# Splitting the preparation of an expert's weights into three pieces at three places of the expert's steps

## The chip, the cores and the metric

The kernel runs on one core of one Trainium2 chip. The metric is the device time of one execution in microseconds (us), and lower is better. A profile of one execution lists, for every engine of the core, each instruction with its start and its duration, and what ended the idle time before it. The engines are TensorE (PE; its weight loads are listed as PEld), VectorE (DVE), ScalarE (ACT), GpSimd (POOL) and SyncE (SP), which issues most of the transfers.

## The reference

The reference is one transformer block on x of 4 x 1024 tokens of 128 numbers: attention with 8 heads and a clipped relative bias, and then a mixture of experts with two experts per token.

```
x = x + layernorm(attention(layernorm(x)))
# the feed-forward part, on xf = layernorm(x), 4096 tokens
top-2 of softmax(rms(xf) @ router_w.T) over 8 experts; capacity 640 tokens each
xg   = xf[dispatch]                          # 8 x 640 x 128
gate = silu(xg @ rg[e])                      # rg: 8 x 128 x 512
up   = xg @ ru[e]                            # ru: 8 x 128 x 512
eout = (gate * up) @ rd[e]                   # rd: 8 x 512 x 128
routed = scatter-add of eout * weight
shared = (silu(xf @ sg) * (xf @ su)) @ sd    # sg, su: 128 x 1024, sd: 1024 x 128
x = x + layernorm(shared + routed)
```

## The kernel before

Every large product is made from three half-precision matmuls: each factor is split into a high half (the number cast to f16) and a low half (the rest), and `split_product` (L1447 to L1449) adds hi·hi, hi·lo and lo·hi in PSUM. So every operand of a product, weights too, needs a cast on ScalarE (`copy`, L1001, or `scaled`, L1004) and a difference on VectorE.

The work runs in stages: attention in eight groups of heads, with side work woven in; the shared feed-forward for batches 0 and 1 (`shared`, 16 steps each); the eight experts; the shared feed-forward for batches 2 and 3, together with the sum of the parts and the last layernorm.

An expert has 640 rows and eight steps (STEPS = 8): four column blocks of 128 hidden units by two halves of 320 rows. A step is a gate product and an up product on TensorE (`gate_up`, into the banks psS[0] and psS[1], two of each in turn), the silu on ScalarE (`gates`, L1192), the product of silu and up on VectorE (`hidden`, L1988), the cast of that product on ScalarE (`expert_hidden_hi`, recorded at L1001) and its low half on VectorE (`expert_hidden_lo`, L1978, called the difference below). The product of a step waits until the difference of two steps before is finished, because they share a buffer (`utR`), and the gate or up product of a step waits until the silu or the product of two steps before has read its bank. An expert's rows are loaded from DRAM, transposed on TensorE (`rows_T`, L1515), cast on ScalarE (`rows_hi`, L1001, 128x640) and split on VectorE (`rows_lo`, L1971, called the rows' difference below, with a small copy, L1972). The down projection of an expert (`expert_down`, 60 matmuls) needs all its differences; its result is copied by ScalarE (`store_out`, L1004 with 128x640) and scattered to DRAM by GpSimd (L947).

There is no planner in this stage: every engine's order is written out by hand, and engines meet in semaphores. TensorE's order for expert e is: steps 3 to 5, the transposes for expert e+1, steps 6 and 7, steps 0 to 2 of expert e+1 (`begin`, AHEAD = 3), the down projection of e. Ahead of step 0, `begin` waits for the rows' low half and the gate and up weights:

```
pe.wait_ge(s_eTl, e + 1)
pe.wait_ge(s_ewl, e + 1)
gate_up(e, par, range(AHEAD))
```

ScalarE and VectorE follow the same steps. Their weight work lies at the end of such a cycle: behind step 2 of expert e+1 they prepare gate and up of expert e+2 in one instruction of 1024 columns and down of expert e+1 in one of 512 (`gate_up_weights`, `down_weights`; casts recorded at L1004, splits at L1953). Buffers are double (`par`). For experts 0 and 1 this is done in the shared stage of batch 1, at the steps SPLIT_AT = (8, 10, 14). SyncE loads the weights of expert e+2 (`load_weights`, L717 and L718) when both splits of expert e are done, behind the load of its rows (L722).

In the rows of the trace, buffers that are views of other buffers bear the other's name: the expert's weights are `Q`, its rows, silu and product `K`, its hidden halves `probs`, and psM and psO `psX`.

Of the kernel before, what the change touches and what calls it, by code (L numbers as in the profile page):

```python
# [14 lines left out]
P = 128  # L15
# [14 lines left out]
WSCALE, HSCALE = 64.0, 16.0  # L30
# [7 lines left out]
IR, IS = 512, 1024  # L38
# [260 lines left out]
def hold(eng, passed):  # L299

    eng.sem_inc(passed, 1)
# [33 lines left out]
def sandwich_kernel(nc, x, W_qk, W_v, W_out, b_out, conv, router_w, rg, ru, rd, sg, su, sd, out):  # L335
    with ExitStack() as ctx:
# [6 lines left out]
        def sem(name):  # L343
            return ctx.enter_context(nc.semaphore(name))
# [114 lines left out]
        ew_st = Q1f[:, 0:2 * EW].rearrange("p (a w) -> p a w", a=2)  # L459
# [3 lines left out]
        ew_hi = Q2[:, :, :].rearrange("p h n -> p (h n)")[:, 0:2 * EW].rearrange("p (a w) -> p a w", a=2)  # L463
# [92 lines left out]
        s_h = sem("hidden_ready")  # L556
        s_dn = sem("shared_down_ready")
        s_shc = sem("shared_copied")
        s_ew = [sem(f"expert_weights_loaded{i}") for i in range(2)]
        s_exg = [sem(f"expert_rows_loaded{i}") for i in range(2)]  # L560
        s_ewh = sem("expert_weights_hi_ready")
        s_ewl = sem("expert_weights_lo_ready")
# [10 lines left out]
        s_edh = sem("expert_down_weights_hi_ready")  # L573
# [38 lines left out]
        def _(sp):  # L612
# [98 lines left out]
                first(2 * i + 4, at_even, SIDE_EVEN, i + 1)  # L711
            max_rows(N_GROUPS - 1, 1, AT_7, SIDE_7, 1, 1)

            def load_weights(e, par):
                one = lambda w: w[bass.ds(e, 1)].rearrange("a p i -> (a p) i")
                for k, w in enumerate((rg, ru)):
                    sp.dma_start(ew_st[:, par, k * IR:(k + 1) * IR], one(w)).then_inc(s_ew[par], 16)  # L717
                sp.dma_start(ew_st[:, par, 2 * IR:].rearrange("p (c d) -> p c d", c=CR),  # L718
                             rd[bass.ds(e, 1)].rearrange("a (c p) d -> (a p) c d", p=P)).then_inc(s_ew[par], 16)

            def load_rows(e, par):
                sp.dma_start(xg[:, par, :, :],  # L722
                             xg_t[bass.ds(e, 1)].rearrange("a p s d -> (a p) s d")).then_inc(s_exg[par], 16)
# [1 line left out]

            sp.wait_ge(s_sc, N_GROUPS * UNITS)
            for par in range(2):
                load_weights(par, par)
            sp.wait_ge(s_scat, SCAT * B)
            for par in range(2):  # L730
                load_rows(par, par)
            with sp.Fori(0, E // 2 - 1) as i:
                for par in range(2):
                    sp.wait_ge(s_eT, 2 * i + par + 1)
                    hold(sp, s_spass)
                    sp.wait_ge(s_dstl, 2 * i + par + 1)
                    hold(sp, s_spass)
                    load_rows(2 * i + 2 + par, par)
                    sp.wait_ge(s_ewl, 2 * i + par + 1)
                    hold(sp, s_spass)  # L740
                    sp.wait_ge(s_edl, 2 * i + par + 1)
                    hold(sp, s_spass)
                    load_weights(2 * i + 2 + par, par)

            sp.wait_ge(s_eofree, E + 2)
            for n in range(NH * B):
# [252 lines left out]
        def _(act):  # L999
# [3 lines left out]
            def scaled(dst, src, by):  # L1003
                return nc.scalar.activation(dst, src, ACT.Copy, scale=by)  # L1004
# [148 lines left out]
            for i, use in enumerate(END):  # L1153
                b, k = END_AT[use[2:]]
                end_hooks[b].setdefault(k, []).append(lambda i=i, use=use: side_use(AT_END, i, use[1:], None, B - 1))
            def weights(e, i, par, cols, hi_ready):

                act.wait_ge(s_ew[par], 48 * i + 48)
                scaled(ew_hi[:, par, cols], ew_st[:, par, cols], WSCALE).then_inc(hi_ready, 1)

            def gate_up_weights(e, i, par):
                weights(e, i, par, GATE_UP, s_ewh)

            def down_weights(e, i, par):
                weights(e, i, par, DOWN, s_edh)


            end_hooks[1].setdefault(STORE_AT, []).append(lambda: store_sums(0, 0))
            end_hooks[1].setdefault(CS + STORE_AT, []).append(lambda: store_sums(0, 1))
            for k, split in zip(SPLIT_AT, (lambda: gate_up_weights(0, 0, 0), lambda: gate_up_weights(1, 0, 1),  # L1170
                                           lambda: down_weights(0, 0, 0))):
                end_hooks[1].setdefault(k, []).append(split)
            for b in range(2):
                shared(b, end_hooks[b])
# [11 lines left out]
            def gates(e, par, steps):  # L1186
                for j in steps:
                    begun = j >= 1 or not (isinstance(e, int) and e == 0)
                    act.wait_ge(s_ega, e * STEPS + j + 1)
                    if j >= 2 or not (isinstance(e, int) and e == 0):  # L1190
                        act.wait_ge(s_eut, e * STEPS + j - 1)
                    nc.scalar.activation(thR[:, j % 2, :], psS[0][:, (j % 2) * HALF:(j % 2) * HALF + CAP // 2], ACT.Silu,  # L1192
                                         scale=1.0 / WSCALE).then_inc(s_eth, 1)

                    if j >= 1:
                        expert_hidden_hi(e, par, j - 1)
                    elif begun:
                        expert_hidden_hi(e - 1, 1 - par, STEPS - 1)
# [5 lines left out]
                       1.0 / (WSCALE * HSCALE)).then_inc(s_ec, 1)  # L1204

            def expert(e, i, par, more, ahead):
                gates(e, par, range(AHEAD, 6))
                if more:
                    rows_hi(e + 1, 1 - par)
                gates(e, par, range(6, STEPS))  # L1210
                if more:
                    gates(e + 1, 1 - par, range(AHEAD))
                    if ahead:
                        act.wait_ge(s_egu, e * STEPS + STEPS)
                        gate_up_weights(e + 2, i + 1, par)
                    down_weights(e + 1, i + par, 1 - par)
                    store_out(e, par)
                else:
                    expert_hidden_hi(e, par, STEPS - 1)
# [5 lines left out]
            with act.Fori(0, E // 2 - 1) as i:  # L1225
                for par in range(2):
                    expert(2 * i + par, i, par, True, True)
# [32 lines left out]
        def _(pe):  # L1260
# [239 lines left out]
            for i, use in enumerate(END):  # L1500
                b, k = END_AT[use[2:]]
# [30 lines left out]

            def begin(e, par):
                pe.wait_ge(s_eTl, e + 1)
                pe.wait_ge(s_ewl, e + 1)
                gate_up(e, par, range(AHEAD))

# [35 lines left out]
        def _(dve):  # L1573
            v = nc.vector
            c = Chain(dve, s_dve)
# [367 lines left out]
            for i, use in enumerate(END):  # L1943
                b, k = END_AT[use[2:]]
                end_hooks[b].setdefault(k, []).append(
                    lambda i=i, use=use: side_use(AT_END, i, use[1:], None, (N_GROUPS - 1, 1), B - 1))
            for stage in ("y", "x1", "xf"):
                b, k = END_AT["ln", stage]
                end_hooks[b].setdefault(k, []).append(lambda stage=stage: last_ln(AT_END, END, stage, 1))
            def weights(e, par, cols, hi_ready, ready):  # L1950

                dve.wait_ge(hi_ready, e + 1)
                v.scalar_tensor_tensor(ew_lo[:, par, cols], ew_st[:, par, cols], WSCALE, ew_hi[:, par, cols], ALU.mult,  # L1953
                                       ALU.subtract).then_inc(ready, 1)

            def gate_up_weights(e, par):
                weights(e, par, GATE_UP, s_ewh, s_ewl)

            def down_weights(e, par):
                weights(e, par, DOWN, s_edh, s_edl)  # L1960

            for k, split in zip(SPLIT_AT, (lambda: gate_up_weights(0, 0), lambda: gate_up_weights(1, 1),
                                           lambda: down_weights(0, 0))):
                end_hooks[1].setdefault(k, []).append(split)
            for b in range(2):
                shared(b, end_hooks[b])
# [14 lines left out]
            def hidden(e, par, steps):  # L1981
                for j in steps:
                    cols = slice((j % 2) * HALF, (j % 2) * HALF + CAP // 2)
                    dve.wait_ge(s_eth, e * STEPS + j + 1)
                    dve.wait_ge(s_egu, e * STEPS + j + 1)
                    if j >= 2 or not (isinstance(e, int) and e == 0):
                        dve.wait_ge(s_eh, e * STEPS + j - 1)
                    v.scalar_tensor_tensor(utR[:, j % 2, :], thR[:, j % 2, :], HSCALE / WSCALE, psS[1][:, cols],  # L1988
                                           ALU.mult, ALU.mult).then_inc(s_eut, 1)

                    if j >= 1:
                        expert_hidden_lo(e, par, j - 1)
                    elif not (isinstance(e, int) and e == 0):
                        expert_hidden_lo(e - 1, 1 - par, STEPS - 1)

            def expert(e, par, more, ahead):
                hidden(e, par, range(AHEAD, 6))
                if more:
                    rows_lo(e + 1, 1 - par)
                hidden(e, par, range(6, STEPS))  # L2000
                if more:
                    hidden(e + 1, 1 - par, range(AHEAD))
                    if ahead:
                        gate_up_weights(e + 2, par)
                    down_weights(e + 1, 1 - par)
                else:
                    expert_hidden_lo(e, par, STEPS - 1)

# [73 lines left out]
STEPS = 2 * CR  # L2082
AHEAD = 3
SCAT = 16 * 2 * T
assert SLOTS % (P * T) == 0
Y_TILES = 2 * B * N * D // P // N
GATE_UP, DOWN = slice(0, 2 * IR), slice(2 * IR, 3 * IR)
DOWN_AT, SUMS_AT = 2, 5
DOWN_STEPS = range(2, CS)
DOWN_TO = tuple(round(TH * CS * i / len(DOWN_STEPS)) for i in range(len(DOWN_STEPS) + 1))  # L2090
# [3 lines left out]
SPLIT_AT = (8, 10, 14)  # L2094
# [35 lines left out]
```

## Time and profile before

| | us |
|---|---|
| median of 3 runs | 937.86 (937.05 to 938.76) |
| the profiled execution, its own time | 937.76 |
| the span of the profile, from the first to the last instruction | 936.0 |
| TensorE busy | 840.2 (90%) |
| VectorE busy | 678.5 (72%) |
| ScalarE busy | 591.9 (63%) |
| GpSimd busy | 271.2 (29%) |

The expert stage lies between 740 and 836 us of the span. Busy shares are means over stages with different limits, so what a change in one stage is worth has to be read from that stage: from its order of instructions and from what ends the idle times. Busy time of TensorE is modelled and overlaps from one matmul to the next, so its idle times are read from the starts.

### The profile page before, as it was taken

To read this page: it belongs to the slowest core of one execution; us is meant where nothing else is said; L and a number is where in the kernel's file an instruction comes from. 1 tells how busy PE (TensorE), PEld (TensorE's weight loads), DVE (VectorE), ACT (ScalarE), POOL (GpSimd) and SP (SyncE) were. 2 spreads that over 40 slices of the span, in tenths; PEclk is the share of its full clock that TensorE was granted. 3 is DMA by queue.
4 is the path that set the end of the run, shared out by engine and by line. 5 is a ranking of instruction groups with operands and counts; after the bars stand their busy time and mean duration, and the time that the engine had idled before them with its cause. 6 is when DMAs were issued, how large, how long until landed. Compare 5 with 4: busy or idle time off the path is not lost.

```text
span 936.0 us, 17655 instructions
## 1 busy us (share of the span) xinstructions
PE 840.2 (90%) x6275; PEld 417.3 (45%) x6275; DVE 678.5 (72%) x1624; ACT 591.9 (63%) x866; POOL 271.2 (29%) x276
## 2 busy tenths in 40 slices
PE   4469799999999999999899999999879999998773
PEld 2124244335434434534343443444446677764433
DVE  7678776676687677588578758762577778876994
ACT  6976447856765775684676667546545677767651
POOL 7130241001322043150215133025233024444773
PEclk9789999999999999999999999999989999999997
DMA  6420740040040041013004004000201123304311
GB/s 183 111 96 1 190 129 23 2 91 2 1 113 1 2 99 39 2 32 82 4 7 117 1 2 112 3 5 13 70 5 34 51 79 116 106 29 119 99 35 35
DMA packets 55051, 52.38 MB, mean 56 GB/s; under 512 B 5833, under 2 KB 41552, under 8 KB 54970
## 3 DMA queue, kind: packets, MB, share of 16 engines
q1 hardware_dynamic: 51642, 46.59, 18.6%
q0 software_dynamic: 3328, 4.73, 1.6%
q8 instruction: 49, 0.80, 0.4%
q14 instruction: 32, 0.26, 0.1%
HBM read 20.72 MB, written 16.02 MB: 39 GB/s over the span
## 4 chain that ended last, share of the span: by engine, by line
PE 67%; DVE 15%; ACT 6%; issue 5%; DMA 2%; POOL 2%; SPq 1%; DVEq 0%; ACTq 0%; POOLq 0%
PE psX L1370 12%; PE psX L1321 11%; PE psS L1396 10%; PE psS L1397 10%; DVE mxh L1711 3%; PE psS L1447 3%; DVE probs L1925 3%; PE psS L1448 2%; PE psS L1449 2%; PE psS L1399 2%; PE psX L1447 2%; PE psX L1449 2%; PE psX L1448 2%; DVE V L1934 2%; PE psX L1324 1%
## 5 line engine op out<-in xcount | busy, mean ns | idle before, releaser
L1711 DVE TENSOR_REDUCE mxh<-psX 128x1 f32<-128x512 f32 x496 | 325.0, 687 | 109.6 <-PE psX L1324 68.4
L1057 ACT ACTIVATE probs<-psS 128x1024 f32<-128x1024 f32 x256 | 260.1, 1024 | 179.6 <-PE psS L1399 130.7
L1396 PE MATMUL psS<-Q,K 128*128 128x512 f16 x512 | 194.2, 379 | 3.2 <-issue 2.3
L1397 PE MATMUL psS<-Q,K 128*128 128x512 f16 x512 | 194.1, 379 | 0.0
L1321 PE MATMUL psX<-K,Q 128*128 128x512 f16 x496 | 180.7, 385 | 10.9 <-DVE mxh L1711 6.9
L1370 PE MATMUL psX<-probs,V 128*32 128x512 f32 x1024 | 137.2, 608 | 0.1
L1321 PEld LDWEIGHTS psX<-K,Q 128*128 128x128 f16 x496 | 46.3, 98 | 118.4 <-issue 63.2
L1399 PEld LDWEIGHTS psS<-devS,both_of 128*128 128x128 f16 x576 | 56.0, 97 | 68.3
L775 POOL TENSOR_TENSOR rstd<-vare,mhalf 128x4 f32<-128x4 f32 (+1 forms) x27 | 36.0, 1335 | 165.2 <-DVE vare L1594 153.5
L1396 PEld LDWEIGHTS psS<-Q,K 128*128 128x128 f16 x512 | 50.3, 98 | 60.7 <-ACT probs L1057 14.1
L860 POOL MEMSET Q<- 1x2048 f16 x12 | 21.6, 1798 | 183.8 <-PE psX L1292 183.5
L1399 PE MATMUL psS<-devS,both_of 128*128 128x84 f16 (+2 forms) x576 | 71.3, 197 | 0.0
L947 POOL DMA_INDIRECT y_dram<-K,dst_of x40 | 41.0, 1025 | 91.7 <-ACT K L1004 81.9
L1447 PE MATMUL psS<-xT,sw_hi 128*128 128x512 f16 x128 | 50.5, 395 | 18.5 <-DVE V L1934 14.2
L1324 PE MATMUL psX<-devM,flip 128*128 128x148 f16 x308 | 66.0, 214 | 0.0
L1934 DVE SCALAR_TENSOR_TENSOR V<-V,psS 128x512 f32<-128x512 f32 x64 | 43.6, 685 | 27.9 <-PE psS L1449 14.8
L1397 PEld LDWEIGHTS psS<-Q,K 128*128 128x128 f16 x512 | 49.9, 97 | 23.4
L1001 ACT ACTIVATE probs<-V 128x512 f16<-128x512 f32 x64 | 40.1, 626 | 26.9 <-DVE V L1934 26.6
L1139 ACT ACTIVATE V<-psS 128x512 f32<-128x512 f32 x64 | 37.5, 590 | 23.8 <-PE psS L1449 23.6
L889 POOL DMA_INDIRECT xg_dram<-xfw,slot x48 | 47.1, 982 | 18.3 <-issue 13.8
L1001 ACT ACTIVATE pair_hi<-psX 128x512 f16<-128x512 f32 x59 | 35.2, 596 | 27.2 <-PE psX L1292 27.0
L1925 DVE TENSOR_TENSOR probs<-V,probs 128x512 f16<-128x512 f32 x64 | 51.2, 801 | 0.6
(255 smaller groups left out, 1617.4 us busy)
## 6 DMA issues: line engine op xcount, KB each, us to landing
xs<-in_L_attn_x_dram SPq DMA_DIRECT2D x8, 512.0 KB, 5.0
Q<-Q SPq DMA_DIRECT2D x16, 256.0 KB, 4.1
K<-K SPq DMA_DIRECT2D x16, 256.0 KB, 4.5
Q<-QL SPq DMA_DIRECT2D x16, 256.0 KB, 4.8
K<-KL SPq DMA_DIRECT2D x16, 256.0 KB, 5.1
y_dram<-xfw SPq DMA_DIRECT2D x8, 512.0 KB, 6.3
xg_dram<-xfw SPq DMA_DIRECT2D x5, 528.0 KB, 5.6
K<-xg_dram SPq DMA_DIRECT2D x8, 330.0 KB, 3.0
```

The lines of the kernel that those rows point to most:

```text
L1001: return nc.scalar.activation(dst, src, ACT.Copy)
L1057: nc.scalar.activation(probs[:, u % 8, :], psS[u % 2][:], ACT.Exp, scale=SCALE).then_inc(s_exp, 1)
L1321: last = mm(dst, Q1[:, hd, qt * P:(qt + 1) * P], K1[:, hd, h * HALF:(h + 1) * HALF], start=True, stop=not pieces)
L1324: last = mm(dst[:, a:z], flip[:], devM[:, hd, c:c + z - a], start=False, stop=True)
L1370: last = mm(psO[32 * g:32 * g + 32, 0:HALF], V[:, hg, t, g, :], probs[:, slot, (g % 2) * HALF:(g % 2 + 1) * HALF], start=(t == 0), stop=(t ...
L1396: mm(o, K1[:, hd, kt], Q1[:, hd, cols], start=True, stop=False)
L1397: last = mm(o, K2[:, hd, kt], Q2[:, hd, cols], start=False, stop=not pieces)
L1399: last = mm(o[:, x:z], both_of[of][:], devS[:, hd, c:c + z - x], start=False, stop=j == len(pieces) - 1)
L1447: mm(o, l_hi, r_hi, start=start, stop=False)
L1711: v.tensor_reduce(mxh[:, a, g * TH + qt % TH, h:h + 1], src, AX_X, ALU.max).then_inc(free, 1)
L1925: v.tensor_tensor(hS[:, hf, c, 1, :], ut[:, kk % 2, :], hS[:, hf, c, 0, :], ALU.subtract).then_inc(s_h, 1)
L1934: v.scalar_tensor_tensor(ut[:, k % 2, :], th[:, k % 2, :], HSCALE / WSCALE, psS[1][:, (k % 2) * HALF:(k % 2 + 1) * HALF], ALU.mult, ALU.mu ...
```

## The change

The weights of an expert are no longer prepared as gate with up and down, but as three pieces of 512 columns: gate, up, down. The gate piece of expert e+2 stays behind step 2 of expert e+1. The up piece of expert e+1 is moved to the middle of expert e, between step 4 and step 5, ahead of the rows' cast and difference; the down piece of expert e is moved behind step 6 of expert e itself. SyncE loads gate and up when the up split is done, and down when the down split is done, with semaphores of their own. TensorE waits for gate and up weights with two semaphores in place of one. In the shared stage the three hooks now hold gate 0, up 0 and gate 1 in place of gate and up 0, gate and up 1, down 0. The core of the diff follows, in the order SyncE, ScalarE, TensorE, VectorE.

```diff
-            def load_weights(e, par):
-                one = lambda w: w[bass.ds(e, 1)].rearrange("a p i -> (a p) i")
+            def load_gate_up(e, par):
                 for k, w in enumerate((rg, ru)):
-                    sp.dma_start(ew_st[:, par, k * IR:(k + 1) * IR], one(w)).then_inc(s_ew[par], 16)
+                    sp.dma_start(ew_st[:, par, k * IR:(k + 1) * IR],
+                                 w[bass.ds(e, 1)].rearrange("a p i -> (a p) i")).then_inc(s_ew[par], 16)
+
+            def load_down(e, par):
                 sp.dma_start(ew_st[:, par, 2 * IR:].rearrange("p (c d) -> p c d", c=CR),
-                             rd[bass.ds(e, 1)].rearrange("a (c p) d -> (a p) c d", p=P)).then_inc(s_ew[par], 16)
+                             rd[bass.ds(e, 1)].rearrange("a (c p) d -> (a p) c d", p=P)).then_inc(s_ewd[par], 16)
...
                     load_rows(2 * i + 2 + par, par)
                     sp.wait_ge(s_ewl, 2 * i + par + 1)
                     hold(sp, s_spass)
+                    load_gate_up(2 * i + 2 + par, par)
                     sp.wait_ge(s_edl, 2 * i + par + 1)
                     hold(sp, s_spass)
-                    load_weights(2 * i + 2 + par, par)
+                    load_down(2 * i + 2 + par, par)
...
+            def gate_weights(i, par):
+
+                act.wait_ge(s_ew[par], 32 * i + 32)
+                scaled(ew_hi[:, par, GATE], ew_st[:, par, GATE], WSCALE).then_inc(s_egh, 1)
+
+            def up_weights(i, par):
+
+                act.wait_ge(s_ew[par], 32 * i + 32)
+                scaled(ew_hi[:, par, UP], ew_st[:, par, UP], WSCALE).then_inc(s_ewh, 1)
+
+            def down_weights(i, par):
+
+                act.wait_ge(s_ewd[par], 16 * i + 16)
+                scaled(ew_hi[:, par, DOWN], ew_st[:, par, DOWN], WSCALE).then_inc(s_edh, 1)
...
             def expert(e, i, par, more, ahead):
-                gates(e, par, range(AHEAD, 6))
+                gates(e, par, range(AHEAD, 5))
+                if more:
+                    up_weights(i + par, 1 - par)
+                gates(e, par, range(5, 6))
                 if more:
                     rows_hi(e + 1, 1 - par)
-                gates(e, par, range(6, STEPS))
+                gates(e, par, range(6, 7))
+                down_weights(i, par)
+                gates(e, par, range(7, STEPS))
                 if more:
                     gates(e + 1, 1 - par, range(AHEAD))
                     if ahead:
                         act.wait_ge(s_egu, e * STEPS + STEPS)
-                        gate_up_weights(e + 2, i + 1, par)
-                    down_weights(e + 1, i + par, 1 - par)
+                        gate_weights(i + 1, par)
                     store_out(e, par)
...
                 pe.wait_ge(s_eTl, e + 1)
+                pe.wait_ge(s_egl, e + 1)
                 pe.wait_ge(s_ewl, e + 1)
...
-            for k, split in zip(SPLIT_AT, (lambda: gate_up_weights(0, 0), lambda: gate_up_weights(1, 1),
-                                           lambda: down_weights(0, 0))):
+            for k, split in zip(SPLIT_AT, (lambda: gate_weights(0, 0), lambda: up_weights(0, 0), lambda: gate_weights(1, 1))):
...
             def expert(e, par, more, ahead):
-                hidden(e, par, range(AHEAD, 6))
+                hidden(e, par, range(AHEAD, 5))
+                if more:
+                    up_weights(e + 1, 1 - par)
+                hidden(e, par, range(5, 6))
                 if more:
                     rows_lo(e + 1, 1 - par)
-                hidden(e, par, range(6, STEPS))
+                hidden(e, par, range(6, 7))
+                down_weights(e, par)
+                hidden(e, par, range(7, STEPS))
                 if more:
                     hidden(e + 1, 1 - par, range(AHEAD))
                     if ahead:
-                        gate_up_weights(e + 2, par)
-                    down_weights(e + 1, 1 - par)
+                        gate_weights(e + 2, par)
```

## Rows read from the trace of the kernel before

**Rows 1.** Stretch: us, busy us of PE, PEld, DVE, ACT, POOL; granted clock; DMA.

```profile
762.97:774.14 11.17, 10.87 (x115) 8.23 (x114) 9.66 (x21) 8.90 (x21) 5.13 (x5) 1.00 0.43 133
774.14:785.42 11.28, 10.87 (x115) 8.24 (x114) 9.68 (x21) 8.88 (x21) 5.07 (x5) 1.00 0.38 111
```

**Rows 2.** Waits of TensorE, 740 to 840 us: total, times, longest.

```profile
PEld psS L1447 <- DVE K L1988: 5.1, 17, 0.4
...
PE psS L1447 <- DVE K L1971: 3.8, 8, 1.7
```

**Rows 3.** The chain that ended last, in one cycle: start, duration, what.

```profile
763.57 0.44 ACT K L1192
...
764.03 0.41 DVE K L1988
...
766.89 0.83 DVE K L1971
...
767.84 0.31 PE psS L1447
```

**Rows 4.** VectorE's instructions in order of time: start, duration.

```profile
766.48 0.48 DVE L1978 TENSOR_TENSOR probs<-K,probs 128x320 f16<-128x320 f32 x1
...
767.69 0.48 DVE L1988 SCALAR_TENSOR_TENSOR K<-K,psS 128x320 f32<-128x320 f32 x1
768.09 0.48 DVE L1978 TENSOR_TENSOR probs<-K,probs 128x320 f16<-128x320 f32 x1
768.70 0.49 DVE L1988 SCALAR_TENSOR_TENSOR K<-K,psS 128x320 f32<-128x320 f32 x1
...
772.62 1.83 DVE L1953 SCALAR_TENSOR_TENSOR Q<-Q 128x1024 f16<-128x1024 f32 x2
775.29 0.49 DVE L1988 SCALAR_TENSOR_TENSOR K<-K,psS 128x320 f32<-128x320 f32 x1 [0.84 <-ACT K L1192]
```

**Rows 5.** ScalarE's instructions in order of time, the same cycle.

```profile
765.01 0.44 ACT L1192 ACTIVATE K<-psS 128x320 f32<-128x320 f32 x1
...
765.96 0.70 ACT L1001 ACTIVATE K<-psX 128x640 f16<-128x640 f32 x1
...
771.55 1.56 ACT L1004 ACTIVATE Q<-Q 128x1024 f16<-128x1024 f32 x2
774.14 0.70 ACT L1004 ACTIVATE K<-psX 128x640 f32<-128x640 f32 x1 [1.03 <-PE psX L1449]
```

**Rows 6.** TensorE's weight loads that had to wait, the same cycle.

```profile
769.25 0.10 PEld L1447 LDWEIGHTS psS<-K,Q 128*128 128x128 f16 x1 [0.35 <-DVE K L1988]
...
770.17 0.10 PEld L1447 LDWEIGHTS psS<-K,Q 128*128 128x128 f16 x1 [0.26 <-DVE K L1988]
```

**Rows 7.** All engines in order of time, end of the shared stage.

```profile
737.79 0.62 ACT L1004 ACTIVATE Q<-Q 128x512 f16<-128x512 f32 x1
...
738.08 0.69 DVE L1925 TENSOR_TENSOR probs<-V,probs 128x512 f16<-128x512 f32 x1
...
738.69 0.69 DVE L1953 SCALAR_TENSOR_TENSOR Q<-Q 128x512 f16<-128x512 f32 x1
...
739.78 0.69 DVE L1934 SCALAR_TENSOR_TENSOR V<-V,psS 128x512 f32<-128x512 f32 x1 [0.41 <-PE psS L1449]
```

**Rows 8.** Waits of TensorE from 720 to 743 us.

```profile
PE psS L1447 <- DVE K L1971: 1.7, 1, 1.7
```

**Rows 9.** VectorE, then TensorE's weight loads, behind the eighth expert.

```profile
837.06 1.29 DVE L1934 SCALAR_TENSOR_TENSOR V<-V,psS 128x512 f32<-128x512 f32 x2
...
837.80 0.10 PEld L1447 LDWEIGHTS psS<-xT,sw_hi 128*128 128x128 f16 x1 [0.39 <-DVE V L1934]
```

**Rows 10.** The chain that ended last, from 826 us on.

```profile
846.37 0.60 ACT K L1004
```

**Rows 11.** SyncE's transfers in order of time; the page's issues.

```profile
763.52 0.33 SPq L717 DMA_DIRECT2D Q<-in_L_ffn_rg_dram  x1
...
K<-xg_dram SPq DMA_DIRECT2D x8, 330.0 KB, 3.0
```

More of the change, by code:

```diff
@@ L558, in sandwich_kernel @@
         s_shc = sem("shared_copied")
-        s_ew = [sem(f"expert_weights_loaded{i}") for i in range(2)]
+        s_ew = [sem(f"expert_gate_up_loaded{i}") for i in range(2)]
+        s_ewd = [sem(f"expert_down_loaded{i}") for i in range(2)]
+        s_egh = sem("expert_gate_weights_hi_ready")
+        s_egl = sem("expert_gate_weights_ready")
         s_exg = [sem(f"expert_rows_loaded{i}") for i in range(2)]
@@ L727, in _ @@
             for par in range(2):
-                load_weights(par, par)
+                load_gate_up(par, par)
+                load_down(par, par)
             sp.wait_ge(s_scat, SCAT * B)
@@ L1155, in _ @@
                 end_hooks[b].setdefault(k, []).append(lambda i=i, use=use: side_use(AT_END, i, use[1:], None, B - 1))
[L1156 to L1165, printed above, removed]
+            def gate_weights(i, par):
[7 more added lines that the diff above has]
+                scaled(ew_hi[:, par, DOWN], ew_st[:, par, DOWN], WSCALE).then_inc(s_edh, 1)
             end_hooks[1].setdefault(STORE_AT, []).append(lambda: store_sums(0, 0))
             end_hooks[1].setdefault(CS + STORE_AT, []).append(lambda: store_sums(0, 1))
-            for k, split in zip(SPLIT_AT, (lambda: gate_up_weights(0, 0, 0), lambda: gate_up_weights(1, 0, 1),
-                                           lambda: down_weights(0, 0, 0))):
+            for k, split in zip(SPLIT_AT, (lambda: gate_weights(0, 0), lambda: up_weights(0, 0), lambda: gate_weights(0, 1))):
                 end_hooks[1].setdefault(k, []).append(split)
@@ L1954, in weights, with gate_weights, up_weights @@
                                        ALU.subtract).then_inc(ready, 1)
-            def gate_up_weights(e, par):
-                weights(e, par, GATE_UP, s_ewh, s_ewl)
+            def gate_weights(e, par):
+                weights(e, par, GATE, s_egh, s_egl)
+            def up_weights(e, par):
+                weights(e, par, UP, s_ewh, s_ewl)
             def down_weights(e, par):
                 weights(e, par, DOWN, s_edh, s_edl)
-            for k, split in zip(SPLIT_AT, (lambda: gate_up_weights(0, 0), lambda: gate_up_weights(1, 1),
-                                           lambda: down_weights(0, 0))):
+            for k, split in zip(SPLIT_AT, (lambda: gate_weights(0, 0), lambda: up_weights(0, 0), lambda: gate_weights(1, 1))):
                 end_hooks[1].setdefault(k, []).append(split)
@@ L2086 @@
 Y_TILES = 2 * B * N * D // P // N
-GATE_UP, DOWN = slice(0, 2 * IR), slice(2 * IR, 3 * IR)
+GATE, UP, DOWN = slice(0, IR), slice(IR, 2 * IR), slice(2 * IR, 3 * IR)
 DOWN_AT, SUMS_AT = 2, 5
```

## The prediction

> **What bounds the kernel now.** The change touches only the expert stage, so I read the trace by stage and not by the shares of the whole span. First the stretches of one expert each (from one store of an expert's output by ScalarE to the next) [rows 1]: the time is 11.17 and 11.28 us in turn, TensorE is busy for 10.87 of it, its clock is granted in full (1.00, the 2.4 GHz level), VectorE has 9.7 us of work and ScalarE 8.9. So TensorE bounds the cycle, with a few tenths lost to waits. Next, who makes it wait [rows 2]: almost only VectorE. L1988 is the product of silu and up, L1971 the low half of the next expert's transposed rows. Last, the chain of waits through one cycle [rows 3] and the engines' own order [rows 4, 5], which say why.
>
> The cycle has two halves. In the first, TensorE runs the first three gate-and-up steps of the next expert and then the down projection of the present one. ScalarE and VectorE do the weight casts and splits there, and both have time left: ScalarE idles 1.03 us before it can store the expert's output, because it waits for the last matmul of the down projection, and VectorE idles 0.84 us until ScalarE's silu of step 3 comes [rows 4, 5]. In the second half the chain is ScalarE's silu at 763.57, VectorE's first product at 764.03, three products and differences one after the other, the rows' difference (L1971) at 766.89, and then TensorE's first matmul of the next expert at 767.84 [rows 3]. After that TensorE still waits for the product of step 7, until 769.25, and for the next expert's first product, until 770.17 [rows 6]. Here VectorE is the path, and TensorE's end of the down projection, which releases the next cycle, moves with it.
>
> **The change part by part.** *At the end of a cycle* ScalarE's two casts (1.56 us) and VectorE's two splits (1.83 us) become one cast and one split of 512 columns. What is removed lies before the idle 1.03 and 0.84 us [rows 4, 5], and what ends those idle times is TensorE's down projection and the silu behind it. So this removal gives nothing; it makes two idle times longer.
>
> *In the middle* of an expert two splits of 512 columns are put in: the next expert's up weights ahead of the rows' difference, and this expert's down weights ahead of the product of step 7. One such split takes 0.69 us and its cast 0.62 us in the trace, where they have the same shape in the shared stage [rows 7]. What does an inserted split cost on VectorE? A difference and the product behind it start 0.61 us apart (768.09 to 768.70), because that product waits until the difference is finished. An instruction that waits for nothing starts 0.40 us after one of these two (767.69 to 768.09; the rows' difference 766.48 to 766.89), and the one behind a 0.69 us instruction starts 0.60 us after it (the difference at 738.08, then the split at 738.69) [rows 3, 4, 7]. With the split between them the product therefore starts 0.40 + 0.60 = 1.00 us after the difference, not 0.61: 0.39 us more. A part of the split falls into a gap that exists already. That sort of filling is in the trace too: with the rows' difference between them, difference and product are 1.21 us apart (766.48 to 767.69), its 0.82 less its overlap, plus the small copy behind it. Bounds of the price: 0 if some other gap took all of it, and 0.62 if ScalarE's cast and not VectorE's split set the time. I take 0.39.
>
> The rows show that the next instruction starts before the former one ends (0.60 us behind one of 0.69) [rows 7]. The Trainium skill (VectorE: DVE Perf Modes, "The DRAIN you can't avoid") says that the next operation isn't started until the pipe of the one before is empty. By that rule the split would cost 0.69 + 0.49 - 0.61 = 0.57 us and the sum below would be some 2.7 us larger, 946.6, close to the case of the casts below; these rows speak against it for instructions that wait for nothing.
>
> Does ScalarE keep up? Its order gets a cast ahead of the silu of step 5 (765.01). That silu moves by some 0.45 us and the rows' high half (765.96, 0.70 us long, so done at 766.66) by some 0.2, to 766.9 [rows 5]. The rows' difference needs it at 766.89 + 0.39 = 767.28, so VectorE stays the later one. The second cast stands ahead of the silu of step 7, which VectorE needs 0.78 us later than now. So the two casts cost nothing by themselves; without this cover the price is the 0.62 above.
>
> Now TensorE. Its first matmul of the next expert waits for the rows' difference: 0.39 us later. The second half of the next expert's step 1 waits for the product of step 7, which now has two splits ahead of it: 0.78 us later. The first product of the next expert follows it on VectorE, again 0.78, and so does the down projection, whose matmuls run back to back. TensorE waits at all three places already [rows 6], so the delay has no slack to go into. Its end releases ScalarE's store and the next cycle. Cost of a cycle: 0.78 us. TensorE also gets one more wait, for a semaphore that is long set. Between the end of the rows' difference (766.89 + 0.83) and the matmul (767.84) lie 0.12 us now [rows 3], with three waits to pass; a released single wait leaves about 0.06 (the product from 768.70, 0.49 long, to 769.25) [rows 4, 6], so I put 0.04 us on one more. On ScalarE and VectorE the added waits are passed while the engine works.
>
> There are seven passages from one expert to the next: 7 x (0.78 + 0.04) = 5.74 us. The eighth expert has no rows' difference behind it and gets only its down split, ahead of the product of step 7. That product stands in front of the first products of the shared stage (837.06), for which TensorE waits (until 837.80) [rows 9]: 0.39 us more.
>
> *The shared stage ahead of the experts.* Three splits are put at the same three steps, two of them 512 instead of 1024 columns wide. In this stretch TensorE's only wait for another engine is the 1.7 us for the first rows' difference [rows 8], and the third split ends within an idle time of VectorE [rows 7]. So nothing is gained or lost. The missing splits (up of expert 1, down of expert 0) are those that expert 0 now does inside, and they are counted in its passage.
>
> *Loads.* The transfers are the same. SyncE asks for gate and up of an expert before the split of the down weights of the one two before, and for the down weights behind it; the load of rows behind that wait comes perhaps 2 us later than now. Today gate and up are asked for at 763.52 and cast from 771.55 on [rows 5, 11]; with the change more than a whole cycle lies between, and rows are loaded two experts ahead. So nothing waits. If that cover were gone, a cast would wait out a load: 3.0 us is what the load of rows, 330 KB, takes to land [rows 11], and the weights are 256 KB each. GpSimd's scatter of an expert's output only follows ScalarE's store.
>
> *The end.* The last output store is on the chain (846.37) [rows 10], and scatter, reload and sums follow it, so the delay reaches the end in full.
>
> Sum: 5.74 + 0.39 = 6.1 us on the profiled execution's 937.76, which is 943.9. That execution lies 0.1 us from the median of the three runs (937.86), so no correction is needed. I call a difference under 0.2%, 1.9 us, no change: that is about what a measurement of this kernel tells.
>
> **The rivals.** *Only one of the two insertions counts*: the delay of the down split is swallowed where TensorE's own order is late too. Then 7 x (0.39 + 0.04) = 3.0, so 940.8. Against it: TensorE's waits at 769.25 and 770.17 [rows 6].
>
> *The casts decide*: if ScalarE is the later one at both places, each insertion costs its 0.62 us: 7 x (1.24 + 0.04) + 0.62 = 9.6, so 947.4. For it: only some 0.4 us lie between the end of the rows' high half and its use. Against it: the working above.
>
> *Hidden anyway*: VectorE has more gaps than I see, and only the added wait is left, 0.3 us: 938.1. Against it: the 0.61 us distance is the whole gap there is at each place.
>
> *Faster*: the casts and splits at the end of a cycle hold up the next one. Then VectorE would start the cycle 1.83 - 0.69 = 1.14 us sooner and pay 0.78 in the middle, so 7 x -0.36 + 0.39 = -2.1, which gives 935.6. It decides only if VectorE's idle time before the first product were nil; it is 0.84 us [rows 4]. The Trainium skill (Perfetto Trace Analysis, "Optimizing Scalar/DVE Operations") says that breaking up instructions may let work finish sooner where these engines aren't saturated but make others wait, which is the case here; the rule fits the removal but not the places of insertion.
>
> That the change doesn't do what it says is excluded by the diff: the order on both engines is written out by hand.
>
> **How the numbers follow.** Forecast, 943.9 (by itself 943.0 to 945.0): 0.62. One insertion counts, 940.8: 0.14. Casts decide, 947.4: 0.10. Hidden, 938.1: 0.08. Faster, 935.6: 0.06. Slower than 939.7 therefore has 0.86, within 0.2% 0.08, faster 0.06. The range leaves out the last two and reaches from below the one-insertion case to the cast case: 940.4 to 947.4.
>
> **What would show each step.** In the new trace: cycles of 11.95 to 12.1 us; TensorE's wait for the rows' difference near 0.4 us longer than now; the rows' difference 0.39 us later after the cycle's first product, and the product of step 7 0.78; idle times before the store and before the first product some 0.9 and 1.1 us longer; no idle time that ends with a load. The prediction is wrong if the cycle stays near 11.2, if the silu of step 5 or the rows' high half ends the idle time of VectorE in the middle, or if the clock falls in the longer waits (it was granted in full through the present ones [rows 1]).

## The result and the profile after

The changed kernel takes 942.82 us (median of 5 runs, 942.72 to 944.74), the kernel before 938.0 beside it (5 runs, 937.05 to 939.54). The medians lie 4.8 us apart; the ratio that is estimated from the runs is 1.006, with a 95% interval of 1.0049 to 1.0072, or 4.6 to 6.8 us more. The profiled execution took 942.72 us, with a span of 941.0.

First the stretches, from one store of an expert's output to the next, in the changed kernel: us, busy us of PE, PEld, DVE, ACT and POOL, granted clock, DMA.

```profile
763.64:775.57 11.93, 10.90 (x115) 8.15 (x114) 9.45 (x21) 8.79 (x22) 5.93 (x5) 1.00 0.38 115
775.57:787.60 12.03, 11.00 (x115) 8.16 (x114) 9.47 (x21) 8.85 (x21) 5.58 (x5) 1.00 0.35 112
```

The cycle has grown by 0.76 and 0.75 us [rows 1], at an unchanged clock, and VectorE and ScalarE have no more busy time than before. So the work isn't larger; its order is worse. VectorE's order in one cycle shows where (start, duration; lines of the changed kernel: L2005 is the product, L1995 the difference, L1968 the split of weights, L1988 the rows' difference):

```profile
764.70 0.49 DVE L2005 SCALAR_TENSOR_TENSOR K<-K,psS 128x320 f32<-128x320 f32 x1 [2.04 <-ACT K L1202]
...
766.13 0.49 DVE L1995 TENSOR_TENSOR probs<-K,probs 128x320 f16<-128x320 f32 x1
766.53 0.69 DVE L1968 SCALAR_TENSOR_TENSOR Q<-Q 128x512 f16<-128x512 f32 x1
767.13 0.48 DVE L2005 SCALAR_TENSOR_TENSOR K<-K,psS 128x320 f32<-128x320 f32 x1
...
767.93 0.82 DVE L1988 TENSOR_TENSOR K<-psX,K 128x640 f16<-128x640 f32 x1
...
769.13 0.49 DVE L1995 TENSOR_TENSOR probs<-K,probs 128x320 f16<-128x320 f32 x1
769.53 0.69 DVE L1968 SCALAR_TENSOR_TENSOR Q<-Q 128x512 f16<-128x512 f32 x1
770.14 0.48 DVE L2005 SCALAR_TENSOR_TENSOR K<-K,psS 128x320 f32<-128x320 f32 x1
...
773.91 0.68 DVE L1968 SCALAR_TENSOR_TENSOR Q<-Q 128x512 f16<-128x512 f32 x1
776.72 0.49 DVE L2005 SCALAR_TENSOR_TENSOR K<-K,psS 128x320 f32<-128x320 f32 x1 [2.13 <-ACT K L1202]
```

Counted from the first product of the cycle, the rows' difference starts at 3.23 us (767.93 - 764.70) where it was 2.86 (766.89 - 764.03), and the product of step 7 at 5.44 where it was 4.67 [rows 3, 4]. Difference and product stand 1.00 us apart with a split between them (766.13 to 767.13), 0.61 without [rows 4]: an inserted split costs 0.39. At the end of the cycle one split is left, and VectorE's idle time has grown from 0.84 to 2.13 us.

ScalarE in the same cycle (L1011 with 128x512 is a cast of weights, with 128x640 the store; L1202 the silu; L1008 with 128x640 the rows' high half):

```profile
765.60 0.63 ACT L1011 ACTIVATE Q<-Q 128x512 f16<-128x512 f32 x1
766.12 0.44 ACT L1202 ACTIVATE K<-psS 128x320 f32<-128x320 f32 x1
...
766.80 0.71 ACT L1008 ACTIVATE K<-psX 128x640 f16<-128x640 f32 x1
...
772.98 0.61 ACT L1011 ACTIVATE Q<-Q 128x512 f16<-128x512 f32 x1
775.57 0.70 ACT L1011 ACTIVATE K<-psX 128x640 f32<-128x640 f32 x1 [1.98 <-PE psX L1463]
```

The rows' high half is done at 767.51, ahead of the rows' difference at 767.93. ScalarE's idle time before the store has grown from 1.03 [rows 5] to 1.98 us, and what ends it is still TensorE. TensorE's weight loads that had to wait, in that cycle:

```profile
768.88 0.10 PEld L1461 LDWEIGHTS psS<-K,Q 128*128 128x128 f16 x1 [0.96 <-issue]
...
770.67 0.10 PEld L1461 LDWEIGHTS psS<-K,Q 128*128 128x128 f16 x1 [0.73 <-DVE K L2005]
771.59 0.10 PEld L1461 LDWEIGHTS psS<-K,Q 128*128 128x128 f16 x1 [0.26 <-DVE K L2005]
```

These answer to [rows 6]: the wait for the product of step 7 was 0.35 us and is 0.73, that for the next expert's first product is 0.26 in both. The 0.96 before step 0 is the wait for the rows' difference, though the profile calls it issue: 768.88 is 0.13 after the end of the rows' difference (767.93 + 0.82), and the matmul that goes with this load is put down to that difference. The matmul in the changed kernel, and then the same one before:

```profile
768.89 0.31 PE L1461 MATMUL psS<-K,Q 128*128 128x320 f16 x1 [0.63 <-DVE K L1988]
...
767.84 0.31 PE L1447 MATMUL psS<-K,Q 128*128 128x320 f16 x1 [0.29 <-DVE K L1971]
```

TensorE's idle time here has grown by 0.34 us.

The last store of the expert stage in the chain that ended last, which answers to [rows 10]:

```profile
851.95 0.60 ACT K L1011
```

It comes 5.58 us later than before. The span is only 5.0 us longer, as the part behind the store's start took 89.05 us where it had taken 89.63 (936.0 - 846.37); GpSimd's wait there for the first reload of the expert outputs is 5.46 against 6.05 us, which is as much less. In the profiled runs of the kernels below this part takes 89.13 to 89.73 us, but for e5_after_four with 90.69, where GpSimd also waits 7.25 us for ScalarE at a place where the others wait 5.66. Without the wait for the reload it is 83.55 to 83.64 us in all kernels but e5, before and after too. Neither wait follows what was changed in the expert stage, so I count them as no part of the change.

### The profile page after: what moved, and what is told of

The parts are those of the page before. It is cut to its first block, busy times and chain, and to the rows that moved or that the text cites. A ratio compares the mean times of both kernels' runs of the same rounds, so it can differ in the third digit from the quotient of the medians.

```text
span 941.0 us, 17676 instructions
## 1 busy us (share of the span) xinstructions
PE 842.4 (90%) x6275; PEld 416.7 (44%) x6275; DVE 677.0 (72%) x1632; ACT 591.1 (63%) x874; POOL 275.1 (29%) x276
## 4 chain that ended last, share of the span: by engine, by line
PE 66%; DVE 16%; ACT 6%; issue 6%; DMA 2%; POOL 2%; SPq 1%; DVEq 0%; ACTq 0%; POOLq 0%
PE psX L1384 12%; PE psX L1335 11%; PE psS L1410 10%; PE psS L1411 10%; DVE mxh L1726 3%; DVE probs L1940 3%; PE psS L1461 2%; PE psS L1463 2%; PE psS L1462 2%; PE psS L1413 2%; PE psX L1461 2%; PE psX L1463 2%; PE psX L1462 2%; DVE V L1949 2%; DVE K L2005 1%
## 5 line engine op out<-in xcount | busy, mean ns | idle before, releaser
L1064 ACT ACTIVATE probs<-psS 128x1024 f32<-128x1024 f32 x256 | 260.2, 1024 | 180.6 <-PE psS L1413 131.1
L954 POOL DMA_INDIRECT y_dram<-K,dst_of x40 | 44.9, 1124 | 93.4 <-ACT K L1011 83.7
L1008 ACT ACTIVATE probs<-V 128x512 f16<-128x512 f32 x64 | 40.1, 627 | 27.0 <-DVE V L1949 26.8
L1008 ACT ACTIVATE pair_hi<-psX 128x512 f16<-128x512 f32 x59 | 35.2, 596 | 27.2 <-PE psX L1306 27.0
```

The source lines that it names most:

```text
L1008: return nc.scalar.activation(dst, src, ACT.Copy)
L1064: nc.scalar.activation(probs[:, u % 8, :], psS[u % 2][:], ACT.Exp, scale=SCALE).then_inc(s_exp, 1)
```

## The experiments

The theory: VectorE's order of products and differences is what TensorE waits for in the second half of a cycle, and a split put into that order costs its 0.60 us less the gap that it fills. The rivals: ScalarE's casts pay; cutting the work into three pieces, with more waits and another order of loads, pays; only one of the two places counts.

The table has, for each kernel, the mean cycle from ScalarE's store of the first expert to that of the seventh (six cycles), the starts of the rows' difference and of the product of step 7 counted from the first product of one cycle, and the ratio to the kernel before. (Two cycles in turn differ by some hundredths; in e6 by 0.1, where the other cycle has 2.67 and 4.28.)

| kernel | cycle | rows' difference | product of step 7 | ratio, 95% interval |
|---|---|---|---|---|
| before | 11.24 | 2.86 | 4.67 | 1 |
| changed | 11.99 | 3.23 | 5.44 | 1.006 (1.0049 to 1.0072) |
| e1_up_only | 11.61 | 3.23 | 5.05 | 1.0029 (1.0016 to 1.0042) |
| e2_down_only | 11.61 | 2.85 | 5.05 | 1.0037 (1.0023 to 1.0051) |
| e3_three_at_end | 11.24 | 2.85 | 4.67 | 0.9994 (0.9983 to 1.0005) |
| e4_casts_at_end | 11.99 | 3.24 | 5.44 | 1.0065 (1.0047 to 1.0084) |
| e8_up_behind_rows | 12.22 | 2.86 | 5.66 | 1.0077 (1.0059 to 1.0096) |
| e5_after_four | 11.64 | 3.01 | 5.21 | 1.0022 (1.0010 to 1.0033) |
| e6_before_four | 10.70 | 2.58 | 4.18 | 0.9949 (0.9934 to 0.9964) |
| e7_four_and_store | 10.73 | | | 0.9951 (0.9934 to 0.9968) |

**One place alone.** In e1 the down piece is prepared at the end of a cycle again, in e2 the up piece (VectorE shown, against the changed kernel; ScalarE has the same order, and the first experts' pieces are done in the shared stage). First e1:

```diff
                 hidden(e, par, range(6, 7))
-                down_weights(e, par)
                 hidden(e, par, range(7, STEPS))
...
                         gate_weights(e + 2, par)
+                    down_weights(e + 1, 1 - par)
```

> Only the up piece stays in the middle of an expert; the down piece is back at the end of a cycle. If VectorE's order pays 0.38 us for every inserted split, the cycle is 0.38 us longer than before, seven times: 2.7 us more than before (ratio 1.003), and the rows' difference starts 0.38 us later after the first product of the cycle. If only the down piece mattered (the later product ends last anyway), the time is that of before, within 0.5 us; if the up piece alone set the price, it is the whole 5.3 us.

And e2:

```diff
                 hidden(e, par, range(AHEAD, 5))
-                if more:
-                    up_weights(e + 1, 1 - par)
                 hidden(e, par, range(5, 6))
...
                         gate_weights(e + 2, par)
+                        up_weights(e + 2, par)
```

> Only the down piece stays in the middle, ahead of the product of step 7; the up piece is back at the end of a cycle. If every inserted split costs VectorE 0.38 us, seven cycles and the eighth expert give 8 x 0.38 = 3.0 us more than before (ratio 1.003). TensorE's wait for the rows' difference is as before (0.45 us between the matmuls), that for the product of step 7 longer by 0.38. If the delay of the up piece hides that of the down piece or the other way round, the two runs of one piece don't add up to the change.

Both cycles are 11.61 us, 0.37 more than before, and the two ratios add up to 1.0066, as large as the change within the intervals. So both places count, each with the same price. In e1 the rows' difference is as late as in the changed kernel (3.23), in e2 as early as before (2.85), and the cycle is the same: what it follows is the product of step 7, at 5.05 in both. VectorE in e2, with the split behind the difference of step 5:

```profile
765.42 0.49 DVE L2006 SCALAR_TENSOR_TENSOR K<-K,psS 128x320 f32<-128x320 f32 x1 [1.44 <-ACT K L1203]
...
768.27 0.82 DVE L1989 TENSOR_TENSOR K<-psX,K 128x640 f16<-128x640 f32 x1
...
769.47 0.48 DVE L1996 TENSOR_TENSOR probs<-K,probs 128x320 f16<-128x320 f32 x1
769.87 0.68 DVE L1968 SCALAR_TENSOR_TENSOR Q<-Q 128x512 f16<-128x512 f32 x1
770.47 0.48 DVE L2006 SCALAR_TENSOR_TENSOR K<-K,psS 128x320 f32<-128x320 f32 x1
```

**Three pieces, but all at the end.** VectorE of e3 against the changed kernel; ScalarE likewise.

```diff
-                if more:
-                    up_weights(e + 1, 1 - par)
                 hidden(e, par, range(5, 6))
...
-                down_weights(e, par)
                 hidden(e, par, range(7, STEPS))
...
                         gate_weights(e + 2, par)
+                        up_weights(e + 2, par)
+                    down_weights(e + 1, 1 - par)
```

> Three pieces with the semaphores and loads of the changed kernel, but all three at the end of a cycle, in the idle time of both engines. If only the place costs, the time is that of before within 0.5 us (ratio 0.9995 to 1.0005), with the cycle at 11.2 us. If cutting the work into more pieces, the added semaphores or the other order of loads cost, it stays up to 5.3 us above before.

The cycle is that of before to the hundredth, and the ratio holds 1 in its interval. Three splits of 512 columns there take 1.89 us where two had taken 1.83 [rows 4], and an idle time of 0.93 us is left over, as VectorE's order in e3 shows:

```profile
772.78 1.89 DVE L1968 SCALAR_TENSOR_TENSOR Q<-Q 128x512 f16<-128x512 f32 x3
775.59 0.49 DVE L2006 SCALAR_TENSOR_TENSOR K<-K,psS 128x320 f32<-128x320 f32 x1 [0.93 <-ACT K L1203]
```

So neither the cutting nor the semaphores nor TensorE's added wait nor the loads cost anything that shows. The place does.

**The casts back to the end.** ScalarE of e4 against the changed kernel; VectorE's order is unchanged.

```diff
                 gates(e, par, range(AHEAD, 5))
-                if more:
-                    up_weights(i + par, 1 - par)
                 gates(e, par, range(5, 6))
...
-                down_weights(i, par)
                 gates(e, par, range(7, STEPS))
...
                         gate_weights(i + 1, par)
+                        up_weights(i + 1, par)
+                    down_weights(i + par, 1 - par)
                     store_out(e, par)
```

> VectorE's splits stay in the middle as in the changed kernel; all ScalarE casts go back to the end of a cycle. If VectorE's splits pay, the time is that of the changed kernel, 5.3 us above before (ratio 1.0057), cycle 11.95 us. If ScalarE's casts pay, it falls to that of before, cycle 11.2 us.

Cycle and starts are those of the changed kernel: the casts in the middle cost nothing, and the splits pay all. ScalarE's casts and store at the end of one of these cycles:

```profile
774.33 1.65 ACT L1011 ACTIVATE Q<-Q 128x512 f16<-128x512 f32 x3
776.93 0.70 ACT L1011 ACTIVATE K<-psX 128x640 f32<-128x640 f32 x1 [0.94 <-PE psX L1463]
```

**The up split at a place without a gap.** VectorE of e8 against the changed kernel.

```diff
-                if more:
-                    up_weights(e + 1, 1 - par)
                 hidden(e, par, range(5, 6))
                 if more:
                     rows_lo(e + 1, 1 - par)
+                    up_weights(e + 1, 1 - par)
```

> The changed kernel with VectorE's up split one place later, behind the rows' difference, where no gap is left to fall into (the rows' difference fills it). If the price of a split is its 0.60 us less the gap that it fills, the cycle is 0.21 us longer than that of the changed kernel, 7 x 0.21 = 1.5 us, although the rows' difference comes as early as before: ratio to before 1.007 to 1.008. If what costs is the delay of the rows' difference, the time falls back by half, to 1.003.

The cycle is 12.22 us, 0.23 more than that of the changed kernel, although the rows' difference comes as early as before (VectorE's order in e8):

```profile
763.73 0.49 DVE L2005 SCALAR_TENSOR_TENSOR K<-K,psS 128x320 f32<-128x320 f32 x1 [2.04 <-ACT K L1202]
...
766.59 0.82 DVE L1988 TENSOR_TENSOR K<-psX,K 128x640 f16<-128x640 f32 x1
767.32 0.16 DVE L1989 TENSOR_SCALAR dst_of<-K 128x5 f32 x1
767.39 0.68 DVE L1968 SCALAR_TENSOR_TENSOR Q<-Q 128x512 f16<-128x512 f32 x1
767.99 0.48 DVE L2005 SCALAR_TENSOR_TENSOR K<-K,psS 128x320 f32<-128x320 f32 x1
```

Here the split has the full price, 0.60 us (767.39 to 767.99): the rows' difference already fills the gap behind the difference of step 4. In e2, where the up split stands at the end, the cycle is 0.61 us shorter (11.61). The measured ratio of 1.0077 lies where the gap theory put it, though its interval overlaps that of the change; the cycles tell them apart. One thing more has changed in e8: TensorE's first matmul of the next expert now waits for the up split itself, as these weights are the last thing ready.

```profile
768.32 0.31 PE L1461 MATMUL psS<-K,Q 128*128 128x320 f16 x1 [1.06 <-DVE Q L1968]
```

It starts 4.59 us after the first product of its cycle, against 4.19 in the changed kernel (768.89 - 764.70), so 0.40 us later. The cycle has grown by 0.23 only, as the product of step 7 has (5.44 to 5.66). So here too it is the product of step 7 that the cycle follows, and not the start of the next expert on TensorE.

**The gap taken away.** The product of a step waits for the difference of two steps before because of its two buffers. With four, it waits for the difference of four steps before (at step 3, of three before), and the traces show no gap for it any more. The same edit is made in the changed kernel (e5) and in the kernel before (e6); the casts and differences of the product take their buffer by j % 4 too.

```diff
-        utR = K2f[:, CAP:2 * CAP].rearrange("p (a s) -> p a s", a=2)
+        utR = K2f[:, 4 * CAP:6 * CAP].rearrange("p (a s) -> p a s", a=4)
...
-                    if j >= 2 or not (isinstance(e, int) and e == 0):
-                        dve.wait_ge(s_eh, e * STEPS + j - 1)
-                    v.scalar_tensor_tensor(utR[:, j % 2, :], thR[:, j % 2, :], HSCALE / WSCALE, psS[1][:, cols],
+                    if j >= AHEAD or not (isinstance(e, int) and e == 0):
+                        dve.wait_ge(s_eh, e * STEPS + j - (2 if j == AHEAD else 3))
+                    v.scalar_tensor_tensor(utR[:, j % 4, :], thR[:, j % 2, :], HSCALE / WSCALE, psS[1][:, cols],
```

> The changed kernel with four buffers for the product in place of two, so that a product need not wait for the difference two steps before: the gap of 0.21 us between difference and product is gone, and an inserted split has no gap to fall into. If VectorE's order is the path, it saves 0.21 us where no split or rows' difference stands between, some 0.45 us of a cycle, so 3 us of the 5.3 lost: ratio to the kernel before 1.002. If the path is not VectorE's order (ScalarE, loads), the time stays at 1.006.

> The kernel before with the same four buffers. If VectorE's chain of products and differences is what TensorE waits for, the rows' difference comes 0.2 and the product of step 7 0.4 us earlier in a cycle, and the cycle falls from 11.2 to about 10.7 us: 3.5 to 4 us less than before (ratio 0.996). If TensorE or ScalarE bounds it, no change.

The changed kernel's cycle falls by 0.35 us, of the 0.45 that was expected, and its ratio to 1.0022. Of this 0.23 us lie ahead of the product of step 7 (5.44 to 5.21) and 0.12 behind it, where the next expert's first product follows after 0.80 us (768.70 to 769.50) and not after 0.92 (770.14 to 771.06). The kernel before gains more, 0.54 us a cycle: 932.92 us against 937.19 beside it. In its trace TensorE has no wait left for the product of step 7 or for the next expert's first product, product and difference are 0.40 us apart throughout, and the cycle is 10.7 us with TensorE busy for 10.59. The stretch of one cycle of e6, with the columns of [rows 1]:

```profile
773.21:783.91 10.70, 10.59 (x115) 8.41 (x114) 9.23 (x21) 8.98 (x20) 5.11 (x5) 1.00 0.37 117
```

VectorE's order in that cycle:

```profile
774.36 0.49 DVE L1988 SCALAR_TENSOR_TENSOR K<-K,psS 128x320 f32<-128x320 f32 x1 [1.11 <-ACT K L1192]
...
776.94 0.82 DVE L1971 TENSOR_TENSOR K<-psX,K 128x640 f16<-128x640 f32 x1
777.68 0.16 DVE L1972 TENSOR_SCALAR dst_of<-K 128x5 f32 x1
777.75 0.48 DVE L1988 SCALAR_TENSOR_TENSOR K<-K,psS 128x320 f32<-128x320 f32 x1
778.14 0.48 DVE L1978 TENSOR_TENSOR probs<-K,probs 128x320 f16<-128x320 f32 x1
778.54 0.48 DVE L1988 SCALAR_TENSOR_TENSOR K<-K,psS 128x320 f32<-128x320 f32 x1
```

It beats both kernels, and it shows in the other direction what the change had touched: this order of VectorE. What is left of TensorE's waits in this cycle is the one for the rows' difference:

```profile
777.50 0.30 PE L1449 MATMUL psS<-K,Q 128*128 128x320 f16 x1
...
777.90 0.10 PEld L1447 LDWEIGHTS psS<-K,Q 128*128 128x128 f16 x1 [0.44 <-issue]
777.91 0.31 PE L1447 MATMUL psS<-K,Q 128*128 128x320 f16 x1
```

Two matmuls stand 0.41 us apart here, where the others of these steps follow after 0.14, and the second comes 0.15 after the rows' difference ends (776.94 + 0.82); the profile calls this wait issue again. So some 0.27 us of a cycle are still lost. The rows' difference in turn no longer waits for VectorE's order alone: in the cycle before, VectorE idles 0.18 us ahead of it (at 766.25) until ScalarE's cast of the rows is done. With four buffers the mean cycle is also no longer the start of the product of step 7 plus 6.56 us: it is 11.64 - 5.21 = 6.43 in e5, where TensorE waits for that product but not for the next expert's first, and 10.70 - 4.18 = 6.52 in e6, where it waits for neither.

**And the store behind the silu.** ScalarE of e7 against e6.

```diff
-                gates(e, par, range(AHEAD, 6))
+                gates(e, par, range(AHEAD, AHEAD + 1))
+                if par == 1:
+                    store_out(e - 1, 0)
+                gates(e, par, range(AHEAD + 1, 6))
...
-                    store_out(e, par)
+                    if par == 1:
+                        store_out(e, par)
```

> The kernel before with four buffers, and for the even experts ScalarE's store of the output behind the silu of the next expert's step 3, which starts VectorE's chain. Where the store holds up that silu, the chain starts 0.25 us earlier in four of seven cycles: up to 1 us less than with the four buffers alone (ratio to before 0.995). If after the four buffers TensorE alone sets the cycle, nothing is gained beyond them.

Nothing is gained beyond the four buffers (933.13 and 932.92 us, overlapping intervals); the mean cycle is 10.73 us. This doesn't show that TensorE alone sets the cycle, as the store only holds up the next silu in place of the first. VectorE's second product of such a cycle in e7:

```profile
764.76 0.49 DVE L1992 SCALAR_TENSOR_TENSOR K<-K,psS 128x320 f32<-128x320 f32 x1 [0.39 <-ACT K L1192]
```

It starts 1.28 us after the first product (763.48), against 0.81 in e6 (763.58 to 764.39). Whether a store that holds up neither silu would gain anything stays open.

## Why the prediction was right, and where it was off

The range of 940.4 to 947.4 holds the time, the sign is right, and so is the mechanism. The time lies just below the narrower 943.0 to 945.0, and one term of the sum was mis-sized. Step by step:

- *The removal at the end of a cycle gives nothing*: right. Both idle times grew (to 1.98 and 2.13 us), and e3 shows that the work can stand there for nothing.
- *An inserted split costs 0.39 us, its 0.60 less the gap*: right at both places, 1.00 against 0.61 us in the changed kernel. e1 and e2 measure 0.37 us a cycle for each, e8 the full 0.60 where there is no gap. The rule of the Trainium skill (VectorE: DVE Perf Modes, "The DRAIN you can't avoid"), that the next operation isn't started before the pipe is empty, would have made the split 0.57. The same section of the Trainium skill adds the exception that the prediction took from its rows: "A next op that is not held starts earlier". The traces agree with the exception where nothing is waited for: the product starts 0.60 us behind a split of 0.69. They agree with the rule where the product waits by a semaphore for the difference, 0.61 us behind one of 0.48.
- *ScalarE's casts cost nothing*: right by e4; the rival "the casts decide" is out.
- *TensorE follows*: right. In all kernels with two buffers the mean cycle is the start of the product of step 7 plus 6.55 to 6.57 us (before 11.24 - 4.67, changed 11.99 - 5.44, e8 12.22 - 5.66), wherever the rows' difference stands; with four buffers the distance is smaller, as said above. This also rules out "only one of the two insertions counts".
- *One added wait of TensorE, 0.04 us*: wrong. This is the term that was mis-sized. From the end of the rows' difference to the matmul pass 0.14 us with the added wait (767.93 + 0.82 to 768.89) and 0.14 without (766.88 + 0.82 in VectorE's order, to 767.84; the prediction's 0.12 came from the chain's row), and e3, which has it, keeps the cycle at 11.24. Its 0.28 us in the sum are near 0.
- *A cycle costs 0.78 + 0.04 us*: measured 0.75 (11.99 - 11.24). *The eighth expert 0.39*: from the seventh store to the eighth 16.25 us (835.59 to 851.84), before 15.87: 0.38. From the first rows' difference to that last store the changed kernel takes 110.08 us (741.76 to 851.84), before 104.41: 5.67 more, of 6.1 forecast, and 7 x 0.755 + 0.38 = 5.67 accounts for all of it. The spans differ by 5.0 and not by 5.67, because the stage began 0.09 us earlier and the part behind the last store was 0.58 shorter. This last was luck of the run, and the forecast had no term for it.
- *Shared stage and loads cost nothing*: the first rows' difference stands at 741.76, before at 741.85, and no idle time of ScalarE or VectorE in the expert stage is ended by a transfer of weights.
- *The rival "faster"*, with the rule of the Trainium skill (Perfetto Trace Analysis, "Optimizing Scalar/DVE Operations") that broken-up instructions may finish sooner: e3 breaks them up without moving them and stays at 0.9994. No run here shows a gain from it.

The idle time of VectorE grew by 1.29 us and not by the 1.1 named. The splits at the end had started late by 0.14, because the first waited for its cast of 1024 columns: 0.54 us after the difference in front of it, now 0.40. It costs nothing.

What stays open: why GpSimd's wait for the first reload, which makes the part behind the last store 0.58 us shorter, was shorter in the profiled run of the changed kernel. Over the ten profiled runs it lies between 5.46 and 6.17 us, and no run here shows what sets it.

## What to carry to other kernels

Ask of a piece of side work not how long it is but what stands behind it: in an idle time that another engine ends, 1.9 us of splits are free, while 0.69 us in a chain that the bounding engine waits for costs 0.37 us of a cycle where it stands in a gap, and 0.61 where it doesn't. A gap in an in-order engine that comes from a wait on its own last instruction can be filled at a discount, but if the chain is the path, it is better to remove the gap with more buffers; here that gained 4.3 us where the filling lost 4.8. Count the start of the instruction that is waited for from the first one of its cycle: that one number followed the time in every kernel with two buffers here.

## What was not expected of the hardware

A wait on a semaphore that had long been set didn't show on TensorE's queue (0.14 us between VectorE's end and the matmul with it and without it). And longer waits of TensorE, up to 0.96 us at a weight load, left the granted clock at 1.00 in these cycles.
